# One opening block up to the first counts, and all masks of the first attention on GpSimd

## The chip, the cores and the metric

The kernel runs on the 8 cores of one Trainium2 chip, the same program on each core. The metric is the device time in microseconds of the slowest core. Engines in the rows: PE is TensorE (PEld its weight loads), DVE is VectorE, ACT is ScalarE, POOL is GpSimd, SP is SyncE, which issues most transfers ("SPq" is its queue). A row's "L409" is line 409 of the kernel.

## The reference

Four layers over x (4096 rows of 128), each of the form x = x + layer(layernorm(x)): a graph attention, a small mixture of expert MLPs, a second graph attention, and a causal self attention with a feed forward part. The change lies in the first of them only:

```python
h = inlayer2 @ W.T + b
f1 = h @ w1 + b1
f2 = h @ w2 + b2
logits = f1[:, None] + f2[None, :]
bias_mat = NEG_BIG * (1.0 - (adj_mat > 0).astype(jnp.float32))
coefs = jax.nn.softmax(jax.nn.leaky_relu(logits, LEAKY_SLOPE) + bias_mat, axis=-1)
vals = coefs @ inlayer          # inlayer = layernorm(x)
```

The adjacency matrix is 4096 x 4096 int32, 64 MB, and every core reads all of it in each graph layer.

## The kernel before

**Blocks.** The program is a row of blocks. A block holds one list of instructions for each engine, and the next block starts on every engine only when all engines have finished this one. The order on each engine is the order in which the code is written; engines wait for each other by semaphores. Up to the first attention there are four blocks. (1) `stage_constants`: SP reads X (2 MB) and waits for it; GpSimd makes the constants. (2) `stage_layernorm`, named ln0: VectorE takes the statistics of X and writes the normed rows into `gat_V`; SP issues the small parameters, `in2T` (inlayer2 transposed, 2 MB) and the first 4 reads of the adjacency matrix. (3) The block of `stage_gat_vectors`: TensorE forms f1 and f2 for all rows (`gat_pf`), VectorE turns f2 into 64 buckets (`gat_code`), TensorE adds up `gat_V` (`gat_pS`, L257) and the code (`gat_pT`, L262), and VectorE turns the first 16 reads of the matrix into masks. (4) The block of `stage_gat`, the attention itself.

**Reads and masks.** One read (L559) brings 2 tiles of 128 x 512 int32, 0.5 MB, into one of GAT_SLOTS = 4 slots of `gat_adj`. `to_mask` (L566) turns it into bf16 values 0 or -2^60 in `gat_nm`, which has room for two chunks. Read n waits until read n-4 has been turned into masks. The matrix is 8 chunks of 512 columns; a chunk is 32 tiles, 16 reads.

**The attention.** For a chunk c, TensorE multiplies each mask tile by the code (`count`, L480), which gives, after `choose` on VectorE (L391 to L400), an upper bound of each row's logits. TensorE spreads the result over the partitions (`gat_pr`, `gat_pl`, L493), ScalarE copies one part (L461), and then for each of the 32 tiles: VectorE forms the logits (L409), one engine adds the mask (GpSimd, L370; for every 16th tile VectorE, L417), ScalarE takes the exponential (L469), TensorE multiplies by `gat_V` (L512). The masks and counts of chunk c+1 are made while chunk c runs, one read for every two tiles; in the last chunk none are left. The order of all this is a sorted list of (position, what, chunk, tile), built in `chunk_plan`. There are 8 buffers of logits: VectorE may be at most 8 tiles ahead of ScalarE. Besides, VectorE has per chunk `choose`, a copy (`alone_out`, L424), the division and addition into X (`finish`, L429 and L433) and the statistics for the next norm (L96).

Of the kernel before, what the change touches and what calls it, by code (L numbers as in the profile page):

```python
# [21 lines left out]
P = 128  # L22
N = 4096
D = 128
# [17 lines left out]
DVE_MASKS = 16  # L42
# [54 lines left out]


def stage_constants(k, x):

    nc = k.nc
    x_in, zeroed, made = k.sem("x_in"), k.sem("const_zeroed"), k.sem("const_made")
    with nc.Block() as block:
        @block.sync
        def _(sp):
            sp.dma_start(k.X[:], x.rearrange("(t p) f -> p t f", p=P)).then_inc(x_in, 16)
            sp.wait_ge(x_in, 16)

        @block.gpsimd
        def _(pool):  # L110
            pool.memset(k.ones[:], 1.0).then_inc(made, 1)
            for m in (k.ident, k.identb):
                pool.memset(m[:], 0.0).then_inc(zeroed, 1)
            pool.wait_ge(zeroed, 2)
            for m, fill in ((k.ident, 1.0), (k.identb, 1.0)):
                pool.affine_select(out=m[:], in_=m[:], compare_op=ALU.not_equal, fill=fill, base=0,
                                   pattern=[[-1, P]], channel_multiplier=1).then_inc(made, 1)
# [69 lines left out]
def stage_gat_vectors(k, g, a):  # L187

    nc = k.nc
    with ExitStack() as ctx:  # L190
        in2T = k.sb(ctx, "in2T", [P, N], F32)
# [8 lines left out]
        negbig = k.sb(ctx, "gat_negbig", [P, P], BF16)  # L200
        pA = k.ps(ctx, "gat_pA", [P, 2])
# [5 lines left out]
        loaded, steps, prod, f_done = k.sem("gatv_loaded"), k.sem("gatv_steps"), k.sem("gatv_prod"), k.sem("gatv_f")  # L207
        a_done, ends, spread, summed = k.sem("gatv_a"), k.sem("gatv_ends"), k.sem("gatv_spread"), k.sem("gatv_sum")
        coded, totals, filled, done = k.sem("gatv_coded"), k.sem("gatv_totals"), k.sem("gatv_filled"), k.sem("gatv_done")

        def load(sp):
            sp.dma_start(W[:], a["W"]).then_inc(loaded, 16)
            for i, v in enumerate((a["w1"], a["w2"], a["b"])):
                sp.dma_start(cols[:, i:i + 1], v.rearrange("(p o) -> p o", o=1)).then_inc(loaded, 16)
            for i, v in enumerate((a["b1"], a["b2"])):
                sp.dma_start(cols[:, 3 + i:4 + i], v.rearrange("(o p) -> o p", o=1).broadcast_to([P, 1])).then_inc(loaded, 16)
            sp.dma_start(edge[:], a["bucket_edges"].rearrange("(o n) -> o n", o=1).broadcast_to([P, BUCKETS])).then_inc(loaded, 16)
            sp.dma_start(in2T[:], a["inlayer2T"]).then_inc(loaded, 16)
            for n in range(GAT_SLOTS):
                g.read_adj(sp, a["adjT"], n)  # L220

        stage_layernorm(k, "ln0", g.V[:, :, 0:D], load=load)
        QN = NT // GAT_PAIR
        EARLY = 14
        with nc.Block() as block:
            @block.sync
            def _(sp):
                for n in range(GAT_SLOTS, QN):
                    g.read_adj(sp, a["adjT"], n)

            @block.gpsimd
            def _(pool):
                pool.memset(g.V[:, :, D:D + 1], 1.0).then_inc(filled, 1)
                pool.memset(negbig[:], -BIG).then_inc(filled, 1)

            @block.tensor
            def _(pe):
                pe.wait_ge(loaded, 16 * 8)
# [17 lines left out]
                for t in range(NT):  # L256
                    mm = nc.tensor.matmul(pS[:], k.ones[:], g.V[:, t, :], start=(t == 0), stop=(t == NT - 1))  # L257
                mm.then_inc(summed, 1)

# [3 lines left out]
                mm.then_inc(totals, 1)  # L263

            @block.vector
            def _(dve):
                ch = Chain(dve, steps)
                dve.wait_ge(prod, 1)
                dve.tensor_copy(Ac[:], pA[:]).then_inc(a_done, 1)
                ch.link(dve.tensor_tensor(kap[:], pk[:], cols[:, 3:5], ALU.add))  # L270
                for n in range(EARLY):
                    g.to_mask(dve, n)
                dve.wait_ge(f_done, 1)
                ch.link(dve.tensor_tensor(g.fcol[:], pf[:].rearrange("p t i -> p i t"), kap[:].unsqueeze(2).broadcast_to([P, 2, NT]), ALU.add))
                f2 = g.fcol[:, 1]

# [3 lines left out]
                dve.tensor_scalar(g.f2s[:, 1], f2, 1 - SLOPE, None, ALU.mult).then_inc(done, 1)  # L280
                dve.wait_ge(spread, 1)
# [8 lines left out]
                ch.link(dve.tensor_scalar(place[:], f2, low, inv[:, 1:2], ALU.subtract, ALU.mult))  # L290
                dve.tensor_tensor(g.code[:], place[:].unsqueeze(2).broadcast_to([P, NT, BUCKETS]),
                                  edge[:].unsqueeze(1).broadcast_to([P, NT, BUCKETS]), ALU.is_ge).then_inc(coded, 1)
                for n in range(EARLY, QN):
                    g.to_mask(dve, n)
                dve.wait_ge(summed, 1)
                dve.tensor_copy(g.sumV[:], pS[:]).then_inc(done, 1)
                dve.wait_ge(totals, 1)
                dve.tensor_copy(g.none[:], pT[:]).then_inc(done, 1)


def stage_gat(k, g, adjT):
# [12 lines left out]
    with ExitStack() as ctx:  # L314
# [9 lines left out]
        pc = k.ps(ctx, "gat_pc", [P, CT, BUCKETS])  # L324
# [16 lines left out]

        def chunk_plan(c):

            plan = []
            for j in range(NT):
                plan += [(j - LEAD, "logit", c, j), (j - LEAD + 3.0, "mask", c, j), (j, "exp", c, j), (j + LAG, "values", c, j)]
            plan += [(NT - 1 + LAG + 0.3, "finish", c, 0)]
            plan += [(NT - 1 + LAG + STATS, "stats", c, 0)]
            for q in range(QN):
                plan += [(q * PJ - 42.5, "convert", c, q), (q * PJ - 42.5 + AHEAD + 0.5, "count", c, q)]  # L350
            plan += [(-9.5, "choose", c, 0), (-3.6, "spread", c, 0), (-3.9, "rows", c, 0), (0.2, "alone", c, 0), (-2.2, "alone_out", c, 0)]
            return [(at_ + c * NT, *rest) for at_, *rest in plan]
# [4 lines left out]
        with nc.Block() as block:  # L357
# [6 lines left out]
            def _(pool):  # L364
                for u in range(U):
                    c, j = divmod(u, NT)
                    if not on_dve(u):
                        pool.wait_ge(logits, u + 1)
                        pool.wait_ge(converted, c * QN + j // PJ + 1)
                        pool.tensor_tensor(L[:, u % LS], L[:, u % LS], NM[:, c % 2, j], ALU.add).then_inc(masked_pool, 1)  # L370

            @block.vector
            def _(dve):
                def convert(c, q):
# [3 lines left out]
                    if c >= 2:  # L378
                        last = (c - 2) * NT + (q + 1) * PJ
                        dve.wait_ge(masked_pool, last - dve_masks(last))  # L380
# [31 lines left out]
                def mask(c, j):  # L412

                    u = c * NT + j
                    if on_dve(u):
                        dve.wait_ge(logits, u + 1)
# [1710 lines left out]
```

## Time and profile before

| | |
|---|---|
| median of 3 runs | 1841.92 us (1839.66 to 1843.82) |
| the profiled execution's own time | 1842.04 us |
| its span (core 1, the slowest) | 1840.2 us |
| busy over the span: TensorE, VectorE, ScalarE, GpSimd | 88%, 76%, 61%, 67% |

The span runs from the first to the last instruction of the core. About 2 us lie outside it. The busy shares are averages over all four layers; the change touches the first 450 us, so the rows below are of that stretch.

### The profile page before, as it was taken

The numbers are of one execution on the slowest core, as the hardware profiler recorded it, in microseconds if no ns is written. First come the engines' busy times: TensorE is split into PE (matmuls) and PEld (weight loads), VectorE is DVE, ScalarE is ACT, GpSimd is POOL, SyncE is SP. The second block draws the span as 40 slices with busy tenths as digits, with TensorE's granted clock in tenths as the row PEclk, the third lists the DMA queues.
The fourth block names the chain that finished last, engine by engine and source line by source line (L and its number), as shares of the span: only waits on it lengthen the run. The fifth ranks groups of instructions, "written<-read, shape, count | busy, mean of one in ns | idle before, by whom it ended". The sixth has DMA issues, their size and how long they took to land. (4 is left out here: it accounts for less than half of the span.)

```text
span 1840.2 us, 36639 instructions; the slowest of 8 cores (1831.2 to 1840.2 us)
## 1 busy us (share of the span) xinstructions
PE 1618.0 (88%) x13628; PEld 1028.4 (56%) x13628; DVE 1392.5 (76%) x2623; ACT 1113.6 (61%) x1903; POOL 1235.9 (67%) x1026
## 2 busy tenths in 40 slices
PE   2688888888897989999999999999997699999982
PEld 2588888887644444444444444444554366666661
DVE  4599999997577877777777877787304788888865
ACT  0155444455485766788888888888884444454441
POOL 0298888886342056788888888888982366666660
PEclk9999999999798999999999999999998799999995
DMA  6655555520122012232323232322001400000000
GB/s 188 219 175 177 178 179 181 176 92 17 54 92 63 25 41 95 95 104 87 104 88 104 81 104 84 110 84 93 2 2 33 108 1 1 1 1 1 1 1 11
DMA packets 49961, 149.67 MB, mean 81 GB/s; under 512 B 10197, under 2 KB 14357, under 8 KB 49654
## 3 DMA queue, kind: packets, MB, share of 16 engines
q1 hardware_dynamic: 49206, 145.75, 25.5%
q8 instruction: 107, 1.75, 0.4%
q0 software_dynamic: 576, 1.57, 0.4%
q14 instruction: 72, 0.59, 0.1%
HBM read 141.86 MB, written 0.26 MB: 77 GB/s over the span
## 5 line engine op out<-in xcount | busy, mean ns | idle before, releaser
L1089 POOL TENSOR_TENSOR ga_probs_lo<-ga_probs,ga_probs_hi 128x512 f16<-128x512 f32 x512 | 628.6, 1236 | 157.0 <-ACT ga_probs_hi L1240 142.7
L1108 DVE CUSTOM_DVE_ANT_0 ga_junk<-ga_pm,ga_nm 128x1024 bf16<-128x1024 f32 x256 | 311.8, 1218 | 119.9 <-PE ga_pm L1285 116.4
L370 POOL TENSOR_TENSOR gat_logits<-gat_logits,gat_nm 128x512 f32<-128x512 f32 x240 | 315.0, 1345 | 97.9 <-DVE gat_logits L409 97.9
L1240 ACT ACTIVATE ga_probs_hi<-ga_probs 128x512 f16<-128x512 f32 x512 | 323.3, 631 | 47.9 <-ACT ga_probs L1236 1.5
L1236 ACT ACTIVATE ga_probs<-ga_pt 128x512 f32<-128x512 f32 x512 | 299.7, 585 | 83.7 <-PE ga_pt L1332 81.7
L512 PE MATMUL gat_po<-gat_V,gat_probs 128*128 128x129 f32 x2048 | 281.9, 289 | 35.2 <-ACT gat_probs L469 35.2
L1634 POOL TENSOR_TENSOR sa_probs_lo<-sa_probs 128x1024 f16<-128x1024 f32 (+2 forms) x192 | 216.7, 1142 | 125.5 <-ACT sa_probs L1760 125.0
L469 ACT ACTIVATE gat_probs<-gat_logits,gat_f2s 128x512 f32<-128x512 f32 x256 | 181.4, 722 | 179.5 <-POOL gat_logits L370 131.7
L512 PEld LDWEIGHTS gat_po<-gat_V,gat_probs 128*128 128x128 f32 x2048 | 251.5, 197 | 48.4 <-ACT gat_probs L469 43.2
L1760 ACT ACTIVATE sa_probs<-sa_pt 128x1024 f32<-128x1024 f32 (+15 forms) x256 | 159.7, 625 | 177.8 <-PE sa_pt L1705 176.3
L1332 PEld LDWEIGHTS ga_pt<-identb,ga_nm 128*128 128x128 bf16 x2048 | 158.6, 97 | 123.4 <-issue 1.7
L1332 PE MATMUL ga_pt<-identb,ga_nm 128*128 128x128 bf16 x2048 | 198.7, 219 | 0.0
L1327 PE MATMUL ga_pt<-ga_qA,ga_kA 128*128 128x512 f16 x512 | 196.5, 384 | 1.4 <-DVE ga_Z L1183 0.5
L1342 PE MATMUL ga_poA<-ga_probs_hi,ga_V 128*128 128x512 f16 x512 | 195.1, 381 | 1.6 <-ACT ga_probs_hi L1240 1.4
L1329 PE MATMUL ga_pt<-ga_qB,ga_kB 66*128 66x512 f16 x512 | 195.9, 383 | 0.0
L409 DVE SCALAR_TENSOR_TENSOR gat_logits<-gat_pr,gat_f2s,gat_rows 128x512 f32<-128x512 f32 x256 | 179.4, 737 | 6.4 <-ACT gat_probs L469 3.8
L566 DVE TENSOR_SCALAR gat_nm<-gat_adj 128x1024 bf16<-128x1024 int32 x128 | 146.4, 1146 | 18.7 <-DMA gat_adj<-in_adjT 18.6
L609 DVE TENSOR_SCALAR ga_nm<-ga_adj 128x1024 bf16<-128x1024 int32 x128 | 139.9, 1098 | 7.9 <-PE ga_pt L1332 7.6
L1355 PE MATMUL ga_poB<-ga_probs_lo,ga_V 128*32 128x512 f16 x1024 | 137.4, 383 | 0.0
L1688 PE MATMUL sa_pm<-sa_KS,sa_QS 96*128 96x512 f16 x320 | 126.0, 397 | 11.0 <-PEq L1474 7.5
L1777 DVE TENSOR_REDUCE sa_mx<-sa_pm 128x1 f32<-128x512 f32 x192 | 127.4, 686 | 10.8 <-PE sa_pm L1688 7.6
L1357 PE MATMUL ga_poB<-ga_probs_lo,ga_V 128*1 128x512 f16 x512 | 134.8, 379 | 0.0
(346 smaller groups left out, 2803.8 us busy)
## 6 DMA issues: line engine op xcount, KB each, us to landing
gat_adj<-in_adjT SPq DMA_DIRECT2D x128, 512.0 KB, 4.1
ga_adj<-in_adj SPq DMA_DIRECT2D x128, 512.0 KB, 3.5
in2T<-in_inlayer2T SPq DMA_DIRECT2D x1, 2048.0 KB, 11.0
sa_KS<-sa_khi SPq DMA_DIRECT2D x16, 128.0 KB
sa_QS<-sa_qhi POOLq DMA_DIRECT2D x8, 128.0 KB, 3.8
sa_KS<-sa_klo SPq DMA_DIRECT2D x8, 128.0 KB
sa_causA<-in_causal_rows SPq DMA_DIRECT2D x1, 512.0 KB
sa_QS<-sa_qlo POOLq DMA_DIRECT2D x4, 128.0 KB, 4.6
```

Source lines behind the costliest of these rows:

```text
L370: pool.tensor_tensor(L[:, u % LS], L[:, u % LS], NM[:, c % 2, j], ALU.add).then_inc(masked_pool, 1)
L469: nc.scalar.activation(Pr[:, u % PSL], L[:, u % LS], ACT.Exp, bias=g.f2s[:, 0, j:j + 1]).then_inc(probs, 1)
L512: mm = nc.tensor.matmul(po[:, c % 2, t, 0:D + 1], Pr[:, u % PSL, t * P:(t + 1) * P], g.V[:, j, :], start=(j == 0 and t % 2 == 0), stop=Fal ...
L1089: pool.tensor_tensor(Pl[:, n % HSL], Pr[:, n % PSL], Ph[:, n % HSL], ALU.subtract).then_inc(lows, 1)
L1108: dve.tensor_tensor_reduce(junk[:], pm[:, i % 2], NM[c % 2][:, q // 4, keys], 1.0, -2 * BIG, ALU.add, ALU.max, mx[:, c % 2, h, q // 4, q % ...
L1236: nc.scalar.activation(Pr[:, n % PSL], pt[:, n % 2], ACT.Exp).then_inc(probs, 1)
L1240: nc.scalar.activation(Ph[:, n % HSL], Pr[:, n % PSL], ACT.Copy).then_inc(highs, 1)
L1327: nc.tensor.matmul(pt[:, n % 2], kA[:, h, j * P:(j + 1) * P], qA[:, h, queries], start=True, stop=False, skip_group_check=True)
L1329: nc.tensor.matmul(pt[:, n % 2], kB[0:KB, h, j * P:(j + 1) * P], qB[0:KB, h, queries], start=False, stop=False, skip_group_check=True)
L1332: mm = nc.tensor.matmul(pt[:, n % 2, t * P:(t + 1) * P], NM[c % 2][:, t, j * P:(j + 1) * P], k.identb[:], start=False, stop=(t == CT - 1), ...
L1342: nc.tensor.matmul(poA[:], V[:, j, h, 0:2 * DH], Ph[:, n % HSL], start=(j == 0), stop=(j == NT - 1), skip_group_check=True)
L1634: eng.tensor_tensor(Pl[:, u % PSL, :, o:OWN], Pr[:, u % PSL, :, o:OWN], high(u, o), ALU.subtract).then_inc(done, 1)
```

## The change

Two things are changed, both in the first graph attention. Blocks 1 to 3 become one block, `stage_start`. In it SP issues in the order: W and three columns, `in2T` in two halves, X in two halves, 16 reads of the matrix; three small transfers (`b1`, `b2`, the bucket edges) are issued by GpSimd. In this block the reads have 8 slots (`gat_adj2` holds 4 more). The normed rows are written by ScalarE instead of VectorE; the masks are spread between the steps of VectorE's chains; and the counts of chunk 0, which stood at the head of the attention's block, are interleaved on TensorE with the sum of `gat_V`. Two copies out of PSUM go from VectorE to ScalarE. Second, `DVE_MASKS` and `on_dve` go away: GpSimd adds all 256 masks, where it added 240 and VectorE 16.

```diff
-DVE_MASKS = 16
...
-def stage_constants(k, x):
...
-def stage_gat_vectors(k, g, a):
+def stage_start(k, g, a):
...
+    PIECES = 2
...
+        g.stage_first(k, ctx)
...
         with nc.Block() as block:
             @block.sync
             def _(sp):
-                for n in range(GAT_SLOTS, QN):
+                sp.dma_start(W[:], a["W"]).then_inc(loaded, 16)
+                for i, v in enumerate((a["w1"], a["w2"], a["b"])):
+                    sp.dma_start(cols[:, i:i + 1], v.rearrange("(p o) -> p o", o=1)).then_inc(loaded, 16)
+                for i in range(PIECES):
+                    piece = slice(i * PT * P, (i + 1) * PT * P)
+                    sp.dma_start(in2T[:, piece], a["inlayer2T"][:, piece]).then_inc(in2_in[i], 16)
+                for i in range(PIECES):
+                    sp.dma_start(k.X[:, i * PT:(i + 1) * PT], a["x"][i * PT * P:(i + 1) * PT * P].rearrange("(t p) f -> p t f", p=P)).then_inc(x_in[i], 16)
+                for n in range(QN):
                     g.read_adj(sp, a["adjT"], n)
...
             def _(pe):
...
                 pe.wait_ge(coded, 1)
                 for t in range(NT):
                     mm = nc.tensor.matmul(pT[:], negbig[:], g.code[:, t], start=(t == 0), stop=(t == NT - 1))
                 mm.then_inc(totals, 1)
+                for q in range(QN):
+                    pe.wait_ge(y_done, (q + 1) * GAT_PAIR)
+                    for t in range(q * GAT_PAIR, (q + 1) * GAT_PAIR):
+                        mm = nc.tensor.matmul(pS[:], k.ones[:], g.V[:, t, :], start=(t == 0), stop=(t == NT - 1))
+                    if q == QN - 1:
+                        mm.then_inc(summed, 1)
+                    g.count(pe, k, 0, q)
...
+                dve.wait_ge(late, 16 * 3)
                 ch.link(dve.tensor_tensor(kap[:], pk[:], cols[:, 3:5], ALU.add))
-                for n in range(EARLY):
...
+            @block.scalar
+            def _(act):
+                act.wait_ge(var_in, 1)
+                nc.scalar.activation(std, var, ACT.Sqrt).then_inc(std_out, 1)
+                act.wait_ge(shift_ok, 1)
+                for t in range(NT):
+                    nc.scalar.activation(g.V[:, t, 0:D], k.X[:, t], ACT.Identity, bias=shift[:, t:t + 1], scale=rstd[:, t:t + 1]).then_inc(y_done, 1)
+                act.wait_ge(totals, 1)
+                nc.scalar.activation(g.none[:], pT[:], ACT.Copy).then_inc(done, 1)
+                act.wait_ge(summed, 1)
+                nc.scalar.activation(g.sumV[:], pS[:], ACT.Copy).then_inc(done, 1)
...
             def _(pool):
                 for u in range(U):
                     c, j = divmod(u, NT)
-                    if not on_dve(u):
-                        pool.wait_ge(logits, u + 1)
-                        pool.wait_ge(converted, c * QN + j // PJ + 1)
-                        pool.tensor_tensor(L[:, u % LS], L[:, u % LS], NM[:, c % 2, j], ALU.add).then_inc(masked_pool, 1)
+                    pool.wait_ge(logits, u + 1)
+                    pool.wait_ge(converted, c * QN + j // PJ + 1)
+                    pool.tensor_tensor(L[:, u % LS], L[:, u % LS], NM[:, c % 2, j], ALU.add).then_inc(masked, 1)
...
+    def stage_first(self, k, ctx):
+
+        more = k.sb(ctx, "gat_adj2", [P, GAT_SLOTS, GAT_PAIR, CW], I32)
+        self.staged = [self.adj[:, s] for s in range(GAT_SLOTS)] + [more[:, s] for s in range(GAT_SLOTS)]
...
+    def count(self, pe, k, c, q):
+
+        QN = NT // GAT_PAIR
+        pe.wait_ge(self.converted, c * QN + q + 1)
+        if q == 0 and c >= 1:
+            pe.wait_ge(self.chosen, 3 * c)
+        for j in range(q * GAT_PAIR, (q + 1) * GAT_PAIR):
+            for t in range(CT):
+                mm = k.nc.tensor.matmul(self.pc[:, t], self.masks[:, c % 2, j, t * P:(t + 1) * P], self.code[:, j],
+                                        start=(j == 0 and t == 0), stop=(j == NT - 1), skip_group_check=True)
+        mm.then_inc(self.counted, 1)
```

The order of the instructions is shown at three places. First SP's queue at the start of the program, before (an UNCONDITIONAL_BRANCH is the jump into or out of a block, where the engines wait for each other):

```order
L104 UNCONDITIONAL_BRANCH
L106 DMA X<-in_x 128x32x128
L103 UNCONDITIONAL_BRANCH
L136 UNCONDITIONAL_BRANCH
L212 DMA gat_W<-in_W 128x128
L214 DMA gat_cols<-in_w 128x1 x2
L214 DMA gat_cols<-in_b 128x1
L216 DMA gat_cols<-in_b 128x1 x2
L217 DMA gat_edge<-in_bucket_edges 128x64
L218 DMA in2T<-in_inlayer2T 128x4096
L559 DMA gat_adj<-in_adjT 128x1024 x4
```

And SP's queue of the change, from the program's start to the 16 reads:

```order
L204 UNCONDITIONAL_BRANCH
L206 DMA gat_W<-in_W 128x128
L208 DMA gat_cols<-in_w 128x1 x2
L208 DMA gat_cols<-in_b 128x1
L211 DMA in2T<-in_inlayer2T 128x2048 x2
L213 DMA X<-in_x 128x16x128 x2
L578 DMA gat_adj<-in_adjT 128x1024 x16
```

No block's end stands any more between the read of X and the other transfers, and X has gone behind `in2T`.

Second, TensorE from the spreading of f2's ends (`gat_pe`) to the first chunk's spread (`gat_pr`), before:

```order
L251 MATMUL gat_pe<-ident,gat_ext 128x128 x2
L257 MATMUL gat_pS<-gat_V,ones 128x129 x32
L262 MATMUL gat_pT<-gat_code,gat_negbig 128x64 x32
L225 UNCONDITIONAL_BRANCH
L471 UNCONDITIONAL_BRANCH
L480 MATMUL gat_pc<-gat_code,gat_nm 128x64 x136
L493 MATMUL gat_pr<-ident,gat_m 128x128 x4
```

The same place in the change, its first rows (the last two repeat until all 16 pairs of tiles are through):

```order
L250 MATMUL gat_pe<-ident,gat_ext 128x128 x2
L257 MATMUL gat_pT<-gat_code,gat_negbig 128x64 x32
L262 MATMUL gat_pS<-gat_V,ones 128x129 x2
L588 MATMUL gat_pc<-gat_code,gat_nm 128x64 x8
L262 MATMUL gat_pS<-gat_V,ones 128x129 x2
L588 MATMUL gat_pc<-gat_code,gat_nm 128x64 x8
```

The sum of `gat_V` has moved from ahead of the code to behind it, and the 128 counts of chunk 0 from behind the block's end to ahead of it.

Third, VectorE where a chunk ends and the next begins, inside the attention, before:

```order
L409 SCALAR_TENSOR_TENSOR gat_logits<-gat_pr,gat_f2s,gat_rows 128x512 x2
L566 TENSOR_SCALAR gat_nm<-gat_adj 128x1024
L424 COPY gat_erow<-gat_pl 1x512
L417 TENSOR_TENSOR gat_logits<-gat_logits,gat_nm 128x512
L409 SCALAR_TENSOR_TENSOR gat_logits<-gat_pr,gat_f2s,gat_rows 128x512 x2
L566 TENSOR_SCALAR gat_nm<-gat_adj 128x1024
```

And in the change:

```order
L437 SCALAR_TENSOR_TENSOR gat_logits<-gat_pr,gat_f2s,gat_rows 128x512 x2
L597 TENSOR_SCALAR gat_nm<-gat_adj 128x1024
L445 COPY gat_erow<-gat_pl 1x512
L437 SCALAR_TENSOR_TENSOR gat_logits<-gat_pr,gat_f2s,gat_rows 128x512 x2
L597 TENSOR_SCALAR gat_nm<-gat_adj 128x1024
```

Only VectorE's mask is gone; the rest of the pattern, two tiles of logits and one conversion, stands as it did.

## Rows read from the trace of the kernel before

**Rows 1.** Spans and granted TensorE clock, by die
```profile
die 0 (median of its cores): 1838.2 us, clock 0.956
die 1 (median of its cores): 1835.1 us, clock 0.957
```

**Rows 2.** Timeline from 0 to 33 us: start, duration, engine, line, idle before
```profile
14.31 6.28 DVE L145 BATCH_NORM_STATS2 ln_bn<-X 128x6 f32<-128x128 f32 x32 [14.31 <-PEq L103]
...
17.52 0.43 SPq L218 DMA_DIRECT2D in2T<-in_inlayer2T  x1
...
20.63 0.21 DVE L148 TENSOR_TENSOR ln_st<-ln_bn 128x32 f32<-128x32 f32 x1
...
23.80 8.29 DVE L162 TENSOR_SCALAR gat_V<-X,ln_st 128x128 f32<-128x128 f32 x32
...
32.41 0.56 PE L239 MATMUL gat_pA<-gat_cols,gat_W 128*128 128x2 f32 x2 [32.41 <-PEq L134]
```

**Rows 3.** Four stretches: busy us by engine, granted clock, DMA share, GB/s
```profile
4.00:13.00 9.00, 0.00 (x0) 0.00 (x0) 0.00 (x0) 0.00 (x0) 0.00 (x0) 1.00 0.82 212
20.00:32.00 12.00, 0.00 (x0) 0.00 (x0) 11.29 (x48) 0.23 (x1) 0.00 (x0) 1.00 0.93 331
46.00:58.00 12.00, 2.81 (x13) 2.72 (x14) 5.45 (x12) 0.00 (x0) 0.00 (x0) 1.00 0.96 338
62.00:70.00 8.00, 7.42 (x109) 7.31 (x109) 2.17 (x5) 0.00 (x0) 0.00 (x0) 1.00 0.00 0
```

**Rows 4.** Timeline from 34 to 69 us
```profile
34.08 13.82 PE L246 MATMUL gat_pf<-gat_Ac,in2T 128*128 128x2 f32 x64 [0.25 <-DVE gat_Ac L269]
...
58.10 9.52 PE L257 MATMUL gat_pS<-gat_V,ones 128*128 128x129 f32 x64
58.34 0.29 DVE L282 TENSOR_REDUCE gat_grid<-gat_pe 128x1 f32<-128x128 f32 x1 [1.14 <-PE gat_pe L251]
...
60.16 2.29 DVE L291 TENSOR_TENSOR gat_code<-gat_place,gat_edge 128x2048 bf16<-128x2048 f32 x1
...
68.59 0.23 DVE L298 COPY gat_none<-gat_pT 128x64 f32<-128x64 f32 x1 [0.64 <-PE gat_pT L262]
```

**Rows 5.** Timeline from the third block's end to the first logits
```profile
69.14 3.89 PE L480 MATMUL gat_pc<-gat_code,gat_nm 128*128 128x64 bf16 x128 [0.58 <-PEq L225]
73.34 0.69 DVE L566 TENSOR_SCALAR gat_nm<-gat_adj 128x1024 bf16<-128x1024 int32 x1 [4.53 <-DMA gat_adj<-in_adjT]
...
80.59 1.41 DVE L409 SCALAR_TENSOR_TENSOR gat_logits<-gat_pr,gat_f2s,gat_rows 128x512 f32<-128x512 f32 x2 [1.57 <-ACT gat_rows L461]
```

**Rows 6.** The attention's chunk 297 to 345 us, columns as in rows 3
```profile
297.20:344.72 47.52, 40.92 (x416) 38.89 (x416) 47.31 (x70) 23.10 (x35) 39.50 (x30) 0.96 0.59 178
```

**Rows 7.** GpSimd's adds in that chunk: count, busy, mean ns, idle before
```profile
L370 POOL TENSOR_TENSOR gat_logits<-gat_logits,gat_nm 128x512 f32<-128x512 f32 x30 | 39.5, 1347 | 8.0 <-DVE gat_logits L409 8.0
```

**Rows 8.** Timeline of VectorE and GpSimd around a mask of VectorE
```profile
329.41 1.40 DVE L409 SCALAR_TENSOR_TENSOR gat_logits<-gat_pr,gat_f2s,gat_rows 128x512 f32<-128x512 f32 x2
...
331.86 1.40 DVE L409 SCALAR_TENSOR_TENSOR gat_logits<-gat_pr,gat_f2s,gat_rows 128x512 f32<-128x512 f32 x2
...
333.18 1.44 DVE L566 TENSOR_SCALAR gat_nm<-gat_adj 128x1024 bf16<-128x1024 int32 x1
...
334.54 1.40 DVE L409 SCALAR_TENSOR_TENSOR gat_logits<-gat_pr,gat_f2s,gat_rows 128x512 f32<-128x512 f32 x2
...
339.91 1.39 DVE L409 SCALAR_TENSOR_TENSOR gat_logits<-gat_pr,gat_f2s,gat_rows 128x512 f32<-128x512 f32 x2
...
340.73 2.71 POOL L370 TENSOR_TENSOR gat_logits<-gat_logits,gat_nm 128x512 f32<-128x512 f32 x2 [1.30 <-DVE gat_logits L409]
...
342.35 1.63 DVE L417 TENSOR_TENSOR gat_logits<-gat_logits,gat_nm 128x512 f32<-128x512 f32 x1
343.91 1.40 DVE L409 SCALAR_TENSOR_TENSOR gat_logits<-gat_pr,gat_f2s,gat_rows 128x512 f32<-128x512 f32 x2
```

**Rows 9.** GpSimd in the last chunk, where no conversions are left
```profile
413.28 32.23 POOL L370 TENSOR_TENSOR gat_logits<-gat_logits,gat_nm 128x512 f32<-128x512 f32 x28 [1.29 <-DVE gat_logits L409]
```

**Rows 10.** ScalarE on 128 x 128 tiles in the second layer: min, median, max ns
```profile
L837 ACT ACTIVATE moe_share<-moe_eb,moe_coef x128: 386/390/400, 492.9 to 576.0; 128x128 f32<-128x128 f32 x128
```

More of the change, by code:

```diff
@@ L206, in stage_gat_vectors @@
         pT = k.ps(ctx, "gat_pT", [P, BUCKETS])
[L207 to L224 removed]
+        x_in = [k.sem(f"x_in{i}") for i in range(PIECES)]
+        in2_in = [k.sem(f"in2_in{i}") for i in range(PIECES)]
+        loaded, late = k.sem("gatv_loaded"), k.sem("gatv_late")
+        zeroed, made, filled = k.sem("const_zeroed"), k.sem("const_made"), k.sem("gatv_filled")
+        steps, prod, f_done, shift_ok = k.sem("gatv_steps"), k.sem("gatv_prod"), k.sem("gatv_f"), k.sem("gatv_shift")
+        a_done, ends, spread, summed = k.sem("gatv_a"), k.sem("gatv_ends"), k.sem("gatv_spread"), k.sem("gatv_sum")
+        coded, totals, done = k.sem("gatv_coded"), k.sem("gatv_totals"), k.sem("gatv_done")
+        stats, lsteps, var_in, std_out, y_done, turned, moved = k.norm_sems
+        k.norms += 1
+        mean, var, std, rstd, tmp, shift = (st[:, i] for i in range(6))
         with nc.Block() as block:
@@ L280, in _ @@
                 dve.tensor_scalar(g.f2s[:, 1], f2, 1 - SLOPE, None, ALU.mult).then_inc(done, 1)
+                for n in range(4, 6):
+                    g.to_mask(dve, n)
                 dve.wait_ge(spread, 1)
@@ L410, in logit @@
                                              op0=ALU.add, op1=ALU.max).then_inc(logits, 1)
[L412 to L416, printed above, removed]
-                        dve.tensor_tensor(L[:, u % LS], L[:, u % LS], NM[:, c % 2, j], ALU.add).then_inc(masked_dve, 1)
                 def alone_out(c):
@@ L438, in _ @@
                         logit(c, i)
-                    elif what == "mask":
-                        mask(c, i)
                     elif what == "convert":
@@ L472, in _ @@
             def _(pe):
-                def count(c, q):
-                    pe.wait_ge(converted, c * QN + q + 1)
-                    if q == 0 and c >= 1:
-                        pe.wait_ge(chosen, 3 * c)
-                    for j in range(q * PJ, (q + 1) * PJ):
-                        for t in range(CT):
-                            mm = nc.tensor.matmul(pc[:, t], NM[:, c % 2, j, t * P:(t + 1) * P], g.code[:, j],
-                                                  start=(j == 0 and t == 0), stop=(j == NT - 1), skip_group_check=True)
-                    mm.then_inc(counted, 1)
                 def spread_rows(c):
```

124 lines of the change are left out of this document (71 added, 53 removed).

## The prediction

> **What bounds the kernel now.** I read the comparison of the cores first: the two dies stand 3 us apart at the same clock, so core 1 speaks for all [rows 1]. The change touches only the stretch before 450 us, so I then read the timeline of the start. Every step there waits for a block's end. VectorE has nothing to do until X is in, at 14.3 us; the small transfers and `in2T` are issued only after that, `in2T` at 17.5; TensorE's first matmul waits until VectorE has written all normed rows, at 32.4 [rows 2]. In the third block TensorE's pass over `in2T` takes 13.8 us, the sum of `gat_V` 9.5 us, and the block ends at about 69 us, 0.3 us behind the last copy [rows 4]. The windows show what the transfers could do meanwhile: 331 to 338 GB/s when they run without a gap, 212 GB/s on X, and nothing between 62 and 70 us [rows 3]. So the start is bound by blocks in series, not by bytes: X, `in2T` and 16 reads are 2.1 + 2.1 + 8.4 = 12.6 MB.
>
> Then the attention. In a steady chunk of 47.5 us VectorE is busy 47.3 us, GpSimd 39.5 us with 8.0 us of idle time, all of it waiting for logits of VectorE [rows 6, 7]. But VectorE's work is partly waiting: its conversion takes 1.44 us beside GpSimd [rows 8] and 0.69 us when GpSimd rests [rows 5]. The two engines keep step: logits for two tiles and one conversion every 334.54 - 331.86 = 2.68 us, 42.9 us for a chunk's 16. The other 4.6 us are VectorE's extra work, the two masks among it.
>
> **Part 1, the opening block.** I build its time line from rows; each step is an estimate.
> - Transfers. In2T was issued 3.2 us behind the block's start, after seven small loads [rows 2]; now four of them, about 1.7 us, so `in2T` goes out at 2.5 us and, with some 2 us to its first bytes, flows from 4.5. At 331 GB/s it is in at 10.8; X at 212 GB/s at 20.7; 8.4 MB of matrix at 331 GB/s at 46.0 [rows 3]. The 8 slots let the reads flow while VectorE still waits for X.
> - VectorE. Behind X: half of the statistics (3.2), the chain to the scaled rows (23.80 - 20.63 = 3.2) [rows 2], 8 conversions of 0.69 [rows 5] between the steps (5.5), f2 and its ends (0.5), the grid's chain (60.16 - 58.34 = 1.8) and the code (2.3) [rows 4]. That is 20.7 + 3.2 + 3.2 + 5.5 + 0.5 + 1.8 + 2.3 = 37.2.
> - TensorE. Its pass over `in2T` starts near 8 and ends near 22: hidden behind X. Its chain from 37.2: the 32 products for `gat_pT` at the counts' 3.89/128 us, 1.0; the sum of `gat_V`, 9.5; the counts, 3.9 [rows 4, 5]. End 51.6, and 0.4 for the last copy and the block's end: 52.0. The last read is a mask by 46.7, so TensorE ends the block, not the transfers. ScalarE's normed rows cost 32 x 0.39 = 12.5 us [rows 10] from about 28, two tiles each 0.78, and TensorE needs 0.84 for two tiles: hidden. VectorE's 8.3 us for them [rows 2] are gone from the path.
> - Behind the block nothing changes: VectorE's first conversion still waits 4.5 us for a read issued after the block's end, and the counts that stood beside this wait (until 73.0) were hidden under it [rows 5]. So moving them saves nothing there; their 3.9 us are now paid inside the block. From 69.1 to the first logits at 80.6 stay 11.5 us.
> - Sum: 69.1 - 52.0 = 17 us. One new wait: VectorE's `kap` waits for three transfers issued by GpSimd; behind it stands all of VectorE's list. It has until X is half in, near 16 us, so I put it at nothing. Bounds: with all transfers at 270 GB/s, the middle of 212 and 331 [rows 3] (an estimate), the reads take 6 us longer, the code comes some 4 us later, and the block ends near 56: a gain of 13. If TensorE's loop crawled at the pace of its pass over `in2T`, 0.216 us a matmul pass [rows 4], the 64 passes of the sum would cost 13.8 instead of 9.5 and the counts perhaps twice 3.9: a gain of 9. The other way TensorE can't end before the reads do: at most 69.1 - 47.1 = 22. I take 16.
>
> **Part 2, the masks.** Removed from VectorE: 16 adds; given to GpSimd: 16. What one costs the pace: the step that holds one takes 343.91 - 339.91 = 4.00 us instead of 2.68, and the step after a stall is short, 331.86 - 329.41 = 2.45 [rows 8]. So 1.32 - 0.23 = 1.1 us for each of the 13 masks that stand in chunks with conversions: 14 us. GpSimd has the room: it rests 1.3 us at the tile that VectorE takes from it [rows 8], just where it now has an add of 1.35 us [rows 7]. What comes back: the copy and the statistics on VectorE partly hid in these rests. I take 0.27 us a mask, a quarter of it, bounded by nothing and by the whole 1.1; 13 x (1.1 - 0.27) = 10.8. In the last stretch without conversions GpSimd is the bound, 32.23/28 = 1.15 us an add [rows 9]: three masks move there, +3.5, less the rest of 1.29 ahead of that row and less the slowing by VectorE's adds, about 1. Net +1.2. Part 2: -9.6 us, I take -9.
>
> The Trainium skill (GPSIMD Engine Reference, section 4.1, Engine selection) speaks against this part: an elementwise operation on two tiles belongs on VectorE, GpSimd being about twice slower. By its figures an add would be priced at double, and the move would lose. The trace does not bear it out here: VectorE's mask took 1.63 us beside a busy GpSimd [rows 8], GpSimd's 1.35 [rows 7].
>
> **The sum.** 1842.04 - 16 - 9 = 1817. This execution stands 0.1 us from the median of 1841.92, so it needs no correction. Nothing behind 450 us is touched.
>
> **The rivals.**
> - Only the start pays. The pace of two tiles is kept by GpSimd as well: in a step without stall it has no rest, since two adds of 1.35 us are 2.69. If `choose`, the copy, `finish` and the statistics then stall it as much as the masks did, part 2 is worth nothing or a few us. For: all 8.0 us of rest are waits for VectorE and may simply be shared out anew. Against: the masks' steps are visibly the long ones. 1842 - 16 = 1826.
> - The masks pay more. With VectorE unburdened its lead may grow and swallow the other extras too; a chunk then nears 42.9 us. Half way there is 7 x 2.3 = 16 us, less 1: 1842 - 16 - 15 = 1811. Against: the conversion always waits for GpSimd's next boundary, so VectorE gains no lead in a steady step.
> - The start pays half. TensorE's slow pace, above, or late transfers: 1842 - 9 - 9 = 1824.
> - Slower. GpSimd becomes the bound and none of its rest is filled: 16 x 1.35 = 21.6 us more in the attention, against 16 at the start: 1848. It decides if less than 5.6 us of the rest (8.0 a chunk, seven chunks) is filled.
> - The change does nothing: the transfers, slowed by eight cores reading at once without pause, end the block as late as now, and part 2 is zero: 1842.
>
> **How the numbers follow.** Forecast 0.57 (1812 to 1822), only the start 0.16, masks pay more 0.10, start half 0.08, nothing 0.04, slower 0.05. The range 1808 to 1830 leaves out the slower cases and the far end of the third. A measurement of this kernel can tell about 0.2%, 3.7 us, from no change. Faster by more than that: 0.91; within it 0.04; slower 0.05.
>
> **What would show it.** The first logits near 64 us instead of 80.6; the counts inside the first block, ending near 52, with TensorE and not the last conversion as the end of it; X in at 21; GB/s without a hole up to 46 us. In the attention: 32 adds a chunk on GpSimd at about 1.32, rest down from 8.0 to about 4 us, chunks of 46 us, the last chunk longer by 1 us. Wrong would be: a block that ends after 57 us; VectorE idle at `kap`; chunks of 47.5 us or more, with the rest moved to other steps.

## The result, and the profile after

The changed kernel takes 1821.41 us, the median of four executions (1817.78 to 1824.37), against 1842.87 us of the kernel before on the same chip. The ratio is 0.988, with an interval of 0.9865 to 0.9896: 22 us less (19 to 25). The forecast was 1817 us with a range of 1808 to 1830.

The comparison of the cores of the profiled execution (span, mean granted clock) shows two dies of like clock, and a slowest core that is another one than before:

```profile
core 0: 1822.6 us, clock 0.955
core 1: 1805.5 us, clock 0.963
...
die 0 (median of its cores): 1809.9 us, clock 0.962
die 1 (median of its cores): 1814.6 us, clock 0.960
```

Core 1 alone was 34.7 us faster than in the execution before, the slowest core 17.6 us. So one core cannot be set against one core here. I read three marks on each of the eight cores instead: GpSimd's first add of a mask, its first instruction of the next layer, and the end. "Attention" is the time from the first mark to the second. The means:

| us, mean of 8 cores | first add | attention | all behind it | span |
|---|---|---|---|---|
| before | 78.75 | 386.6 | 1370.7 | 1836.0 |
| after | 67.08 | 377.4 | 1368.9 | 1813.3 |
| difference | -11.7 | -9.2 | -1.8 | -22.7 |

The last column but one is code that the change doesn't touch. By the slowest starter the first add came at 82.03 and comes at 69.98 us, 12.1 us sooner.

**The opening block.** From the timeline of core 0 of the kernel after (columns as in [rows 2]):

```profile
9.28 0.59 PE L235 MATMUL gat_pA<-gat_cols,gat_W 128*128 128x2 f32 x2 [9.28 <-DMA gat_cols<-in_b]
...
12.47 13.78 PE L244 MATMUL gat_pf<-gat_Ac,in2T 128*128 128x2 f32 x64 [1.75 <-DMA in2T<-in_inlayer2T]
...
22.36 3.19 DVE L280 BATCH_NORM_STATS2 ln_bn<-X 128x6 f32<-128x128 f32 x16 [0.96 <-DMA X<-in_x]
...
29.80 12.43 ACT L333 ACTIVATE gat_V<-X,ln_st 128x128 f32<-128x128 f32 x32 [2.36 <-DVE ln_st L297]
...
36.78 2.29 DVE L322 TENSOR_TENSOR gat_code<-gat_place,gat_edge 128x2048 bf16<-128x2048 f32 x1
...
39.21 1.86 PE L257 MATMUL gat_pT<-gat_code,gat_negbig 128*128 128x64 bf16 x32 [6.45 <-DVE gat_code L322]
...
40.88 1.21 PE L262 MATMUL gat_pS<-gat_V,ones 128*128 128x129 f32 x4
...
54.18 0.69 PE L262 MATMUL gat_pS<-gat_V,ones 128*128 128x129 f32 x4
...
54.71 0.40 PE L588 MATMUL gat_pc<-gat_code,gat_nm 128*128 128x64 bf16 x8
54.91 0.28 ACT L337 ACTIVATE gat_sumV<-gat_pS 128x129 f32<-128x129 f32 x1 [12.58 <-PE gat_pS L262]
60.86 0.69 DVE L597 TENSOR_SCALAR gat_nm<-gat_adj 128x1024 bf16<-128x1024 int32 x1 [11.67 <-DMA gat_adj<-in_adjT]
...
68.37 1.41 DVE L437 SCALAR_TENSOR_TENSOR gat_logits<-gat_pr,gat_f2s,gat_rows 128x512 f32<-128x512 f32 x2 [2.03 <-ACT gat_rows L480]
```

They answer to [rows 2, 4, 5]: `gat_pA` at 9.28 instead of 32.41, `gat_code` at 36.78 instead of 60.16, the counts inside the block and done at 55.1 us, the first logits at 68.37 instead of 80.59. VectorE's first add of `kap` came at 10.84, long before X: no wait took its place. In the last row but one a wait stands out: the block ended at about 55.5 us, and the first conversion behind it ran at 60.86, when a read issued after the block's end had landed. The transfers, in windows (columns as in [rows 3]):

```profile
16.00:22.00 6.00, 6.00 (x30) 6.00 (x30) 3.19 (x16) 0.00 (x0) 0.00 (x0) 1.00 0.89 247
...
30.00:46.00 16.00, 7.99 (x85) 7.55 (x86) 11.41 (x25) 12.33 (x33) 0.00 (x0) 1.00 1.00 332
...
44.50:55.00 10.50, 10.50 (x167) 10.26 (x165) 2.52 (x4) 0.09 (x1) 0.00 (x0) 1.00 0.22 85
```

The transfers run at 332 GB/s up to 46 us. From 44.5 to 55 us TensorE is busy for all of 10.5 us, while they fall to 85 GB/s: the reads are in, and TensorE ends the block, as forecast.

**The attention.** A steady chunk in windows, and GpSimd's adds in it (columns as in [rows 7]):

```profile
259.98:305.54 45.56, 41.83 (x425) 38.76 (x424) 45.35 (x68) 23.16 (x33) 43.88 (x32) 1.00 0.57 181
```
```profile
L399 POOL TENSOR_TENSOR gat_logits<-gat_logits,gat_nm 128x512 f32<-128x512 f32 x32 | 43.9, 1408 | 2.5 <-DVE gat_logits L437 2.5
```

The chunks behind it run from 305.54 to 351.94 us, 46.40, and so on in turn: 46 us instead of the 47.52 of [rows 6]. GpSimd now has 32 adds, 43.9 us, and rests 2.5 us in this chunk and 1.7 in the next, instead of 8.0 [rows 7]. Its timeline shows where the rest is: one pause behind every long row of adds.

```profile
259.98 34.30 POOL L399 TENSOR_TENSOR gat_logits<-gat_logits,gat_nm 128x512 f32<-128x512 f32 x25 [1.16 <-DVE gat_logits L437]
295.64 9.58 POOL L399 TENSOR_TENSOR gat_logits<-gat_logits,gat_nm 128x512 f32<-128x512 f32 x7 [1.37 <-DVE gat_logits L437]
305.54 34.28 POOL L399 TENSOR_TENSOR gat_logits<-gat_logits,gat_nm 128x512 f32<-128x512 f32 x25 [0.32 <-DVE gat_logits L437]
...
386.97 41.37 POOL L399 TENSOR_TENSOR gat_logits<-gat_logits,gat_nm 128x512 f32<-128x512 f32 x37 [1.18 <-DVE gat_logits L437]
```

34.30 us for 25 adds is 1.37 us each. The last row is the end of the attention, where no conversions are left: 41.37/37 = 1.12 us.

### The profile page after: what moved, and what is told of

It reads as the page before. It is cut to its first block and busy times, and to the rows that moved or that the text cites. A ratio compares the mean times of both kernels' runs of the same rounds, so it can differ in the third digit from the quotient of the medians.

```text
span 1822.6 us, 36640 instructions; the slowest of 8 cores (1805.5 to 1822.6 us)
## 1 busy us (share of the span) xinstructions
PE 1631.3 (90%) x13628; PEld 1033.7 (57%) x13628; DVE 1369.1 (75%) x2574; ACT 1128.3 (62%) x1937; POOL 1265.0 (69%) x1045
## 3 DMA queue, kind: packets, MB, share of 16 engines
q8 instruction: 107, 1.75, 0.4%
## 5 line engine op out<-in xcount | busy, mean ns | idle before, releaser
L399 POOL TENSOR_TENSOR gat_logits<-gat_logits,gat_nm 128x512 f32<-128x512 f32 x256 | 342.6, 1374 | 81.2 <-DVE gat_logits L437 81.2
L517 PEld LDWEIGHTS gat_po<-gat_V,gat_probs 128*128 128x128 f32 x2048 | 246.8, 193 | 34.5 <-ACT gat_probs L485 23.5
L1718 PE MATMUL sa_pm<-sa_KS,sa_QS 96*128 96x512 f16 x320 | 126.3, 397 | 10.3 <-PEq L1504 7.1
## 6 DMA issues: line engine op xcount, KB each, us to landing
in2T<-in_inlayer2T SPq DMA_DIRECT2D x2, 1024.0 KB, 10.9
```

The lines of the kernel that those rows point to most:

```text
L517: mm = nc.tensor.matmul(po[:, c % 2, t, 0:D + 1], Pr[:, u % PSL, t * P:(t + 1) * P], g.V[:, j, :], start=(j == 0 and t % 2 == 0), stop=Fal ...
```

## The experiments

All times below are ratios to the kernel before, run beside it, with their intervals, and the marks of the table above; before is 1844.2 us there. How well the marks repeat can be read from kernels that share code: the attention of the six kernels in which it is alike took 377.0 to 377.4 us in five and 378.5 us in sum_early, and the first add of three kernels with the old start came at 78.75, 79.20 and 78.47 us.

| | ratio | interval | first add | attention | behind it |
|---|---|---|---|---|---|
| masks_only | 0.9957 | 0.9931 to 0.9984 | 79.20 | 377.0 | 1368.2 |
| start_only | 0.9941 | 0.9919 to 0.9963 | 67.36 | 387.4 | 1371.2 |
| masks_double | 1.0026 | 0.9996 to 1.0056 | 78.47 | 394.1 | 1372.1 |
| four_slots | 0.9858 | 0.9795 to 0.9921 | 69.35 | 377.4 | 1366.3 |
| reads_ahead | 0.9865 | 0.9834 to 0.9896 | 63.31 | 377.2 | 1367.7 |
| sum_early | 0.9852 | 0.9838 to 0.9867 | 63.86 | 378.5 | 1368.9 |
| both | 0.983 | 0.9816 to 0.9843 | 59.94 | 377.4 | 1370.0 |
| conv_act | 0.9555 | 0.9542 to 0.9568 | 59.48 | 326.4 | 1369.5 |

**Each half alone.** The kernel before with all masks on GpSimd:

```diff
-            return u % DVE_MASKS == DVE_MASKS - 1
+            return False
...
-            return u // DVE_MASKS
+            return 0
```

> The kernel before, with all 256 masks on GpSimd and nothing else changed. Theory (VectorE's extra work lengthens the step, about 0.8 us a mask kept): 9 to 10 us less than before, ratio near 0.995; chunks of 46 us instead of 47.5, from 32 adds on GpSimd. Rival A (GpSimd is the bound too, its rests are only shared out anew): no gain, ratio within 0.002 of 1. Rival B (it has no room): up to 20 us slower, ratio 1.01.

And the kernel after with VectorE's 16 masks put back into the attention:

```diff
+DVE_MASKS = 16
...
-                plan += [(j - LEAD, "logit", c, j), (j, "exp", c, j), (j + LAG, "values", c, j)]
+                plan += [(j - LEAD, "logit", c, j), (j - LEAD + 3.0, "mask", c, j), (j, "exp", c, j), (j + LAG, "values", c, j)]
...
+                    if on_dve(u):
+                        dve.wait_ge(logits, u + 1)
+                        dve.tensor_tensor(L[:, u % LS], L[:, u % LS], NM[:, c % 2, j], ALU.add).then_inc(masked_dve, 1)
```

> The change with the 16 masks given back to VectorE. Theory: the start alone is worth 12 us (the mean over the cores of how much earlier GpSimd's first add stands in the two traces), ratio near 0.9935, and with the masks alone it sums to the whole, 0.988. Rival: the two halves are not additive, because the lead that VectorE has at the attention's start is used up by one mask less; then the start alone gives 15 us or more and the masks alone 6 or less, or the reverse.

The masks alone gain 7.9 us (3.0 to 12.7), and 9.6 us in the attention's mark; the start alone gains 10.9 us (6.8 to 14.9), 11.4 us in the mark of the first add. 7.9 + 10.9 = 18.8 us against the whole's 22, with intervals that overlap widely, and the marks add up to the change's: each half moves its own mark and leaves the other where it was, within 0.8 us. So both halves pay, and neither needs the other. "Only the start pays" falls. In start_only the old steps are back in GpSimd's timeline, a rest before every mask of VectorE:

```profile
256.61 2.72 POOL L409 TENSOR_TENSOR gat_logits<-gat_logits,gat_nm 128x512 f32<-128x512 f32 x2 [1.29 <-DVE gat_logits L448]
260.62 7.64 POOL L409 TENSOR_TENSOR gat_logits<-gat_logits,gat_nm 128x512 f32<-128x512 f32 x6 [1.29 <-DVE gat_logits L448]
```

**Twice as many masks on VectorE.** The kernel before with 32 masks on VectorE instead of 16:

```diff
-DVE_MASKS = 16
+DVE_MASKS = 8
```

> The kernel before with every 8th mask on VectorE instead of every 16th: 32 on VectorE, 224 on GpSimd. Theory (a mask on VectorE costs the pace 1.1 us while conversions run): 26 masks with a cost, 13 more than before, so 10 to 14 us more, ratio 1.006 to 1.0075. Rival (the balance of the two engines matters, GpSimd being as near the bound as VectorE): relief of GpSimd pays for it, ratio within 0.002 of 1 or below.

The attention grew by 7.5 us (386.6 to 394.1), less than the 10 to 14 us expected; the whole by 4.8 us (-0.7 to 10.3), which alone would not be told from nothing. So the first 16 masks cost 9.2 to 9.6 us and the next 16 cost 7.5. The working had one price for the masks that stand beside conversions, and a gain of theirs behind the last conversion. The traces show the two apart when the attention is split at its last conversion (means of the cores):

| us | VectorE's masks before the last conversion | first add to last conversion | from there to the last add |
|---|---|---|---|
| masks_only | 0 | 308.3 | 48.0 |
| before | 13 | 318.2 | 46.4 |
| masks_double | 26 | 327.4 | 45.1 |

Up to the last conversion a mask costs 9.9/13 = 0.76 us from masks_only to before, and 9.2/13 = 0.71 us from before to masks_double, where the working had 0.83. Behind it the masks on VectorE save 1.6 and 1.3 us, where the working had 1.2. Behind the last add, up to the next layer, the first 16 masks cost 1.3 us more and the next 16 save 0.3; for that the working had no term. So the sign, the size and the main terms of part 2 hold, with a price somewhat too high. The expectation of 10 to 14 us for this run missed because it counted 1.1 us a mask and nothing that comes back.

**Four slots in the opening block.** The reads get the 4 slots they had:

```diff
-        QN, many = NT // GAT_PAIR, 2 * GAT_SLOTS
+        QN, many = NT // GAT_PAIR, GAT_SLOTS
...
-        before = n + 1 - (GAT_SLOTS if n >= NT // GAT_PAIR + GAT_SLOTS else 2 * GAT_SLOTS)
+        before = n + 1 - GAT_SLOTS
```

> The change with 4 slots for the reads of the start instead of 8. Theory (reads must flow while VectorE waits for X and works through its chain, and TensorE's loop ends the block): reads 4 and on wait for conversions that come from 27 us on, the last read is a mask 3 to 6 us later, near 53 us, but TensorE's loop still ends near 55, so the loss against the change is 0 to 3 us, ratio to before 0.988 to 0.990. Rival (the transfers decide): 6 us or more lost, ratio 0.9915 or more.

As the theory had it (0 to 3 us), the first add came 2.3 us later than after, and the transfers of core 3 between 30 and 46 us ran at 291 GB/s instead of 331. The whole times can't be told apart (0.9858 and 0.988, the first with a wide interval). The marks show what the slots are worth here, some 2 of the start's 12 us: mostly the code comes later (mean 40.80 us instead of 38.62), since VectorE's chain has conversions in it that now wait for reads. The blocks in series, not the slots, were the cost.

**What still waits in the start.** Two edits of the kernel after, one by one and together. In reads_ahead the opening block issues the 4 reads more for which slots become free, so that the attention finds its first ones landed:

```diff
-                for n in range(QN):
+                for n in range(QN + GAT_SLOTS):
                     g.read_adj(sp, a["adjT"], n)
```

> The change, with reads 16 to 19 issued in the opening block instead of at the head of the attention's. Theory (the first conversion behind the block waits 4 to 6 us for a read issued only after the block's end, and choose stands behind it): that wait goes, the first logits come 4 to 5.5 us earlier, the whole is 4 to 5 us below the change, ratio to before near 0.9855. Rival (TensorE's cold start or the transfers behind take it back): less than 2 us.

In sum_early TensorE adds up the first 16 tiles of `gat_V` while it waits for the code:

```diff
+    SOON = 16
...
+                for t in range(SOON):
+                    if t % GAT_PAIR == 0:
+                        pe.wait_ge(y_done, t + GAT_PAIR)
+                    nc.tensor.matmul(pS[:], k.ones[:], g.V[:, t, :], start=(t == 0), stop=False)
                 pe.wait_ge(coded, 1)
```

> The change, with the first 16 of the 32 tiles' sum of gat_V ahead of the code, where TensorE has 6.5 us of nothing to do. Theory (TensorE's loop, not the reads, ends the opening block): the block ends at the last read, near 50 instead of 55 us, first logits and whole 4 to 5 us earlier, ratio near 0.9855. Rival (the reads or the bucket code set the end, TensorE only follows): less than 1.5 us.

> Both of the two edits together. If each removes a wait in series, the gains add: first logits near 58 instead of 67 (mean over the cores), whole 8 to 10 us below the change, ratio to before near 0.983. If they hide behind the same transfer (the reads of matrix tiles 16 and on can't come earlier than the stream gives them, near 51 us for read 16), about 7 us.

Four moments of the start, means of 8 cores: TensorE's first product with the code, the copy of the finished sum, the first step of `choose`, and the first logits. In after and reads_ahead the copy stands within 0.2 us of TensorE's last count, which ends the block. In sum_early and both the sum is complete earlier, and the counts run on until 50.6 and 51.4 us.

| us | code | sum | `choose` | logits |
|---|---|---|---|---|
| before | 65.18 | | 71.45 | 77.91 |
| after | 38.62 | 53.87 | 59.46 | 66.24 |
| reads_ahead | 39.37 | 54.60 | 55.79 | 62.47 |
| sum_early | 39.44 | 46.44 | 56.12 | 63.02 |
| both | 39.30 | 46.50 | 52.38 | 59.10 |

In reads_ahead `choose` follows the sum by 1.2 us instead of 5.6: the wait for the first read is gone, and with it 3.8 us. The conversion right behind the block's end on core 0:

```profile
53.22 0.28 ACT L337 ACTIVATE gat_sumV<-gat_pS 128x129 f32<-128x129 f32 x1 [12.39 <-PE gat_pS L262]
53.81 0.69 DVE L597 TENSOR_SCALAR gat_nm<-gat_adj 128x1024 bf16<-128x1024 int32 x1 [3.81 <-PEq L203]
```

It is released by a sequencer that came into the block, no longer by a DMA. In sum_early TensorE has its sum 7.4 us sooner, but the first add gains only 3.2 us: now the reads end the block (the last read is a mask at 50.2 us in the mean and the last count ends at 50.6, where after had 49.0 and 54.1), and the wait behind it stays. The same core's VectorE:

```profile
49.23 0.69 DVE L604 TENSOR_SCALAR gat_nm<-gat_adj 128x1024 bf16<-128x1024 int32 x1 [0.55 <-DMA gat_adj<-in_adjT]
54.48 0.69 DVE L604 TENSOR_SCALAR gat_nm<-gat_adj 128x1024 bf16<-128x1024 int32 x1 [4.56 <-DMA gat_adj<-in_adjT]
```

Together they give 7.1 us. That is the number which the expectation named for edits that hide behind the same transfer, but it comes out by luck: 7.1 is about the sum of 3.8 and 3.2, so neither hides the other, and each alone is a little short of the 4 us that were expected at least. The whole times of reads_ahead (0.9865) and sum_early (0.9852) don't stand clear of the change's 0.988; that of both does, 0.983 (0.9816 to 0.9843).

**The conversions on ScalarE.** On top of both, ScalarE turns the reads of the attention into masks, where VectorE did. It writes 2^60 a - 2^60, which is the mask of the reference where the entries are 0 or 1, as in this case's inputs.

```diff
-                    if c >= 2:
-                        dve.wait_ge(masked, (c - 2) * NT + (q + 1) * PJ)
-                    g.to_mask(dve, c * QN + q)
...
+                    if what == "convert":
...
+                        nc.scalar.activation(NM[:, c % 2, j * PJ:(j + 1) * PJ], g.staged[slot], ACT.Copy, bias=-BIG, scale=BIG).then_inc(converted, 1)
```

> Both edits, and the conversions of chunks 1 to 7 on ScalarE (copy with scale 2^60 and bias -2^60, which supposes entries of 0 or 1) instead of VectorE. Theory (a conversion on VectorE waits for GpSimd's add to end, then holds up the next, 0.45 us, and this lockstep of 2.68 us for two tiles sets the pace): without it GpSimd adds at 1.12 to 1.15 us, 37 us a chunk, and TensorE (41 us busy a chunk) or ScalarE (23 us and 16 conversions of about 1.05) becomes the bound at 41 to 43 us a chunk instead of 46; 7 x 4 = 25 to 30 us less than without this edit. Rival (VectorE's sheer work or GpSimd's own rate is the bound, or ScalarE's order now delays the exponentials): less than 8 us less, or more time.

It takes 1762.09 us (1759.84 to 1763.07), 82 us less than before and 50 us less than both, where 25 to 30 were expected. A chunk takes 38.69 us, by the window from 179.69 to 218.38 us; below it the groups from 150 to 380 us and two rows of GpSimd:

```profile
179.69:218.38 38.69, 37.92 (x418) 36.90 (x417) 26.60 (x52) 36.28 (x50) 35.86 (x33) 1.00 0.77 218
```
```profile
L406 POOL TENSOR_TENSOR gat_logits<-gat_logits,gat_nm 128x512 f32<-128x512 f32 x183 | 205.0, 1166 | 12.9 <-DVE gat_logits L442 12.9
...
L487 ACT ACTIVATE gat_nm<-gat_adj 128x1024 bf16<-128x1024 int32 x70 | 72.9, 1041 | 0.0
```
```profile
257.08 27.99 POOL L406 TENSOR_TENSOR gat_logits<-gat_logits,gat_nm 128x512 f32<-128x512 f32 x25 [1.25 <-DVE gat_logits L442]
286.65 7.86 POOL L406 TENSOR_TENSOR gat_logits<-gat_logits,gat_nm 128x512 f32<-128x512 f32 x7 [1.57 <-DVE gat_logits L442]
```

GpSimd's adds, untouched, take 27.99/25 = 1.12 us instead of 1.37, and over all 256 of the attention its busy time falls from 342.6 to 286.8 us, 56 us: that is the gain, and a little more. So beside a conversion of VectorE the adds themselves were stretched, 2.68 us for two instead of 2.24, which is 0.44 us for each conversion or 7 us a chunk. Now TensorE (37.92 of 38.69 us), ScalarE (36.28) and GpSimd (35.86) are all nearly full, and VectorE is busy for 26.60. The expectation had the adds right, at 1.12 to 1.15 us. What it had wrong is the next bound: it took TensorE's 41 us a chunk, read beside its waits, for the least that TensorE needs. With the waits gone the same chunk takes it 37.92 us; why its busy time shrank, no run here shows.

## Why the prediction was right, and where its sizes were off

**The start, forecast 16, measured 11.7 (12.1 by the slowest starter): the mis-sized term.** The mechanism is as written: one block, the reads running under VectorE's chain, TensorE at the end of it, the counts paid inside. On core 1, whose rows the sum was made from, even the size came out, by chance: logits at 80.59 before and 64.10 after, 16.5 us. The step that failed is the first one, "core 1 speaks for all". It was read from the spans of the dies. But the spans hold 1370 us of other code, and in the start core 1 was among the last before (logits at 80.59, mean of the cores 77.91) and is the first after (64.10, mean 66.24). The forecast said 80.59 - 63.5 = 17.1 before rounding; 2.7 us of it are missing because the mean core began sooner before, and 2.7 because it ends later than the time line said. Of the second 2.7:
- The code is done at 38.6, not 37.2, since X is late: on core 0 its second half was in at 22.4 (mean of the cores 21.6), not 20.7, and from there VectorE took 16.7 us, forecast 16.5. The transfers began later on every core; the small ones that TensorE waits for landed between 5.5 and 10.2 us, and the pass over `in2T` began between 9.8 and 13.9, not near 8.
- TensorE's chain from there took 15.25 us in the mean, not 14.4. It was warm at 0.76 us for two tiles and their counts, better than the estimate of 0.84; but the 32 products for `gat_pT` took 1.86 us instead of 1.0, and the first pairs of the sum 1.21 us instead of 0.69. In the kernel both, where TensorE works until shortly before the code is ready, they take 1.11 and 0.69 us from the first.
- From the copy of the sum to the logits 12.4 us pass in the mean, of which about 0.6 lie in front of the block's end (the rows of reads_ahead above): 11.8 instead of 11.5. "Nothing changes behind the block" held within a half us in the mean, but not on each core: core 0 waits 5.4 us for the read, where [rows 5] have 4.2 from 69.1 to 73.3.

**The masks, forecast 9, measured 9.2 in the whole and 9.6 alone: right.** The reading that each of VectorE's masks sits in a step that is 1.32 us too long, and that GpSimd rests just then, is confirmed from both sides, by start_only and masks_double. Chunks of 46 us came as said. Two smaller figures didn't: the rest fell to about 2 us, not 4, and the adds take 1.37 us, not 1.32; one makes up for the other. The price of one mask beside conversions is 0.71 to 0.76 us instead of 0.83 (above).

One comparison of the prediction doesn't hold: it set VectorE's 1.63 us for a mask against GpSimd's 1.35 and took VectorE for the slower. VectorE's 1.63 us are mostly a wait for GpSimd. Three rows of core 0 of the kernel before:

```profile
269.15 0.67 DVE L417 TENSOR_TENSOR gat_logits<-gat_logits,gat_nm 128x512 f32<-128x512 f32 x1
```
```profile
409.30 16.81 POOL L370 TENSOR_TENSOR gat_logits<-gat_logits,gat_nm 128x512 f32<-128x512 f32 x15 [1.29 <-DVE gat_logits L409]
```
```profile
421.03 5.62 DVE L417 TENSOR_TENSOR gat_logits<-gat_logits,gat_nm 128x512 f32<-128x512 f32 x1
```

At 269 us GpSimd is at rest (3.13 us, until 270.56), and VectorE's mask takes 0.67 us. At 421 us GpSimd is in the middle of 15 adds without a gap; the mask lasts until 426.65, 0.55 us behind the end of that row of adds at 426.11. The mask of [rows 8] ends 0.54 us behind an add of GpSimd as well (343.98 and 343.44). So VectorE is the faster engine for this add, and the move pays all the same: what a mask on VectorE costs is not only its own 0.67 us, but that the two engines' adds take turns.

Here the Trainium skill can be held against the runs once more. The Trainium skill (SBUF — State Buffer, SBUF: two separate sides) says that VectorE and GpSimd share one pair of ports as an exclusive lock: an operation of VectorE with two SBUF inputs or in a two-port mode and one of GpSimd shut each other out for the whole instruction, whichever starts first. That fits both finds: a mask on VectorE has two such inputs and waits for the end of GpSimd's adds, with GpSimd resting 1.29 to 1.30 us around it, so giving it away cost GpSimd next to nothing; and moving the conversions took the stretch out of the adds. An estimate by the whole 0.69 us of a conversion would be 2.24 + 0.69 = 2.93 us for two adds; the runs show 2.68, so only 0.44 us of the 0.69 are paid here. The Trainium skill (GPSIMD Engine Reference, section 4.1, Engine selection) has GpSimd about twice slower for an add of two tiles. For each engine by itself that is nearly borne out, 1.12 us against 0.67, 1.7 times. The loss that the prediction worked out from it did not come: masks_only gained 9.6 us in the attention.

**The rivals.** GpSimd as the bound, for 1848, asked that less than 5.6 us of its rest be filled in seven chunks together; 5.5 to 6.3 us of 8.0 were filled in each chunk. The slow pace of TensorE in its loop, for 1824, didn't come: 0.76 us for two tiles and their counts against the 1.35 (21.6 us in 16 steps) that it needed. The start's 11.7 us still lie nearer to this rival's 9 than to the forecast's 16. "Only the start pays", 1826, is excluded by masks_only. "The masks pay more", 1811, asked for chunks half way from 47.5 to 42.9 us; they take 46. No change at all, 1842, lies outside the interval.

**What stays open.** The code behind the attention took 1.8 us less in the mean, and between 1364.1 and 1373.8 us on single cores of one execution, with not a line changed. It comes in steps: the second layer takes 114.1 to 114.5 us on some cores and 116.0 to 117.2 on others, in the kernel before as after. Whether the masks or the start have a part in which core gets which, no run here tells. The reported time is that of the slowest core, so it mixes this with the spread of the start.

## What to carry to other kernels

Read a stage's gain on every core at a mark of its own, not from the spans: two starts and one long tail can make any core look typical. When two engines keep step, ask which of their operations wait for or stretch each other, and don't read an engine's speed from an operation that stood beside the other; the one that is cheap by its own duration (0.69 us) may be what the other pays for, and a third engine that does it in 1.04 us can be worth more than any rearrangement of waits. A block's end that stops the reads is paid again at the next block's head; let the last block issue them.

## What the runs showed of the hardware

- VectorE's conversion of 128x1024 int32 takes 0.69 us with GpSimd at rest and 1.44 to 1.45 beside it; GpSimd's add of 128x512 takes 1.12 us alone and two take 2.68 us with a conversion between. ScalarE makes the same conversion in 1.04 us, and GpSimd's adds beside it stay at 1.12.
- VectorE's add of two 128x512 tiles in f32 takes 0.67 us with GpSimd at rest, and took 5.62 us when it began inside a row of GpSimd's adds without a gap: it ended 0.55 us behind that row.
- Who takes the lead sets the step. At the attention's start VectorE has 8 free buffers of logits and runs ahead, two logits and a conversion every 1.92 us, each conversion in 0.67 us; GpSimd then needs 9.88/5 = 1.98 us an add. Once VectorE's lead is used up, at 83 us, the step becomes 2.68 us for two logits, two adds and a conversion. Two rows of VectorE, and GpSimd's over the same time:

```profile
73.35 1.39 DVE L437 SCALAR_TENSOR_TENSOR gat_logits<-gat_pr,gat_f2s,gat_rows 128x512 f32<-128x512 f32 x2
74.67 0.67 DVE L597 TENSOR_SCALAR gat_nm<-gat_adj 128x1024 bf16<-128x1024 int32 x1
```
```profile
72.24 9.88 POOL L399 TENSOR_TENSOR gat_logits<-gat_logits,gat_nm 128x512 f32<-128x512 f32 x5 [0.32 <-DVE gat_logits L437]
```

- After a pause of 6.45 us TensorE's small products took 1.75 times as long for some 5 us (1.21 against 0.69 us for the same four), though the granted clock of that stretch is 1.00 in the window of core 0 of the kernel after (columns as in [rows 3]). The granted clock in the rows does not tell the whole pace after a pause.

```profile
39.00:44.50 5.50, 5.29 (x59) 5.20 (x60) 2.91 (x6) 3.33 (x10) 0.00 (x0) 1.00 1.01 336
```

- Where untouched code takes longer, the granted clock is lower for longer. In the second layer of the kernel after, core 1 (114.5 us) and then core 0 (116.9 us) have this in stretches of 5 us, TensorE alone (us, busy, granted clock, DMA share, GB/s); 0.50 is the lower level, 1.2 GHz. Core 0 stays there for longer:

```profile
446.29:451.29 5.00, 5.00 (x25) 0.50 0.52 209
451.29:456.29 5.00, 5.00 (x9) 0.58 0.00 0
456.29:461.29 5.00, 4.96 (x28) 1.00 0.01 3
```
```profile
449.70:454.70 5.00, 4.99 (x30) 0.63 0.80 270
454.70:459.70 5.00, 5.00 (x25) 0.50 0.38 150
459.70:464.70 5.00, 5.00 (x16) 0.50 0.00 0
464.70:469.70 5.00, 5.00 (x10) 0.66 0.00 0
```

- The first small transfers of a kernel land at 5.5 us on one core and at 10.2 on another, with the same instructions; a single trace can't size what waits for them.
